# Output tiles of early batches: asked for, summed and stored at other slots of the expert turns, and unread TensorE matmuls in two gaps

### Which function is being tuned?

```python
mod = (_silu(c) @ wmod).reshape(8, 6, 1, -1)        # sa, ca, ga, sb, cb, gb
h = _layernorm(x) * (1 + ca) + sa
x = x + ga * attn(h, W)            # h + softmax(h K^T + causal) V
h = _layernorm(x) * (1 + cb) + sb
# sigmoid scores, 4 of 8 groups, 6 of 32 experts, weights sum to 2.5
for e in range(32):
    routed += combine[:, e] * ((silu(h @ g_e.T) * (h @ u_e.T)) @ dn_e.T)
x = x + gb * (routed + shared_expert(h))
```

### What does the change do?

SyncE asks for a turn's two tiles after the turn's fifth row load (k = 4) and no longer after its second (k = 1). VectorE's six steps on them move from k = 0..5 to k = 2..7. ScalarE stores them at k = 1, 2 of the next turn, and no longer at k = 6, 7 of the same one; for this the loop over pairs of turns is shifted by one turn, with the first and the last turn outside it. Between the attention stage's last products and the last batch's transposes, PE does 11 matmuls of 256 columns, and after the last block 34 of 128 columns; nobody reads them.

```diff
+            def summing_turn(b, half, ago):
+                q = HALF_TURNS * b + (FIRST_SUM + half)
+                begin_turn(q)
+                for k in range(XG):
+                    one(XG * q + k, q, k)
+                    in_turn(b, half, k, ago)
...
-            with eng.Fori(0, SUMMED) as b:
-                for half in range(HALF_TURNS):
-                    q = HALF_TURNS * b + (FIRST_SUM + half)
-                    begin_turn(q)
-                    for k in range(XG):
-                        one(XG * q + k, q, k)
-                        in_turn(b, half, k)
+            summing_turn(0, 0, None)
+            with eng.Fori(0, SUMMED - 1) as b:
+                summing_turn(b, 1, (b, 0))
+                summing_turn(b + 1, 0, (b, 1))
+            summing_turn(SUMMED - 1, 1, (SUMMED - 1, 0))
@@ load_tile (SyncE)
-                if k != 1:
+                if k != XG // 2:
                     return
@@ PE
+            def stay_awake(to, times):
+                for _ in range(times):
+                    mm(to[:, 0:D], ident[:], sdn_s[:, 0, :], start=True, stop=True)
@@ attention, last batch
                     turn_table(bank[6], range(1))
+                    stay_awake(bank[0], 11)
@@ after run_blocks on PE
+            for _ in range(34):
+                mm(bank[4][:, 0:P], ident[:], ident[:], start=True, stop=True)
@@ store_sums (ScalarE)
-                if k >= XG - TILES:
-                    j = k - (XG - TILES)
-                    act.wait_ge(out_ready, NT * b + (TILES * half + j + 1))
+                if ago and k in range(1, 1 + TILES):
+                    of, half_of = ago
+                    j = TILES * half_of + k - 1
+                    act.wait_ge(out_ready, NT * of + (j + 1))
                     apart(act)
-                    store_tile(act, NT * b + (TILES * half + j))
+                    store_tile(act, NT * of + j)
...
-            for j in range(NT):
-                act.wait_ge(out_ready, NT * SUMMED + j + 1)
-                store_tile(act, NT * SUMMED + j)
+            for n in range(NT * SUMMED - TILES, NT * SUMMED + NT):
+                act.wait_ge(out_ready, n + 1)
+                store_tile(act, n)
@@ sum_tiles (VectorE): halve, halve, pair_up, finish, gate and add, gate and add
-                if k == 0: ... k == 1: ... k == 2: ... k == 3: ... k == 4: ... k == 5: ...
+                if k == 2: ... k == 3: ... k == 4: ... k == 5: ... k == 6: ... k == 7: ...
```

More of the change, by code:

```diff
@@ L57, in build_adaln_block @@
     SUMMED = (BLOCKS // XG - FIRST_SUM) // HALF_TURNS
+    assert HALF_TURNS == 2
     assert NH == 2 and E == PADS * (FULL // XG - PAD_TURN) and E == 1 << 5 and P == 1 << 7
@@ L496, in last_rows_and_table, with load_tile @@
                 sp.wait_ge(table_loaded, 2)
-            def load_tile(b, half, k):
-                if k != 1:
+            def load_tile(b, half, k, ago):
+                if k != XG // 2:
                     return
@@ L1065, in copy_out, with store_sums @@
                 copy(yb[n], bank[6 + n % 2][:, 0:D]).then_inc(y_ready, 1)
-            def store_sums(b, half, k):
-                if k >= XG - TILES:
-                    j = k - (XG - TILES)
-                    act.wait_ge(out_ready, NT * b + (TILES * half + j + 1))
+            def store_sums(b, half, k, ago):
+                if ago and k in range(1, 1 + TILES):
+                    of, half_of = ago
+                    j = TILES * half_of + k - 1
+                    act.wait_ge(out_ready, NT * of + (j + 1))
                     apart(act)
-                    store_tile(act, NT * b + (TILES * half + j))
+                    store_tile(act, NT * of + j)
             run_blocks(act, [copy_out, copy_rows, copy_hidden, silu], [5, 0, 3, 1], 1, in_turn=store_sums)
-            for j in range(NT):
-                act.wait_ge(out_ready, NT * SUMMED + j + 1)
-                store_tile(act, NT * SUMMED + j)
+            for n in range(NT * SUMMED - TILES, NT * SUMMED + NT):
+                act.wait_ge(out_ready, n + 1)
+                store_tile(act, n)
             def store(n, k):
@@ L1569, in add_tile, with sum_tiles @@
                 v.tensor_tensor(tile, tile, total[j], ALU.add).then_inc(out_ready, 1)
-            def sum_tiles(b, half, k):
+            def sum_tiles(b, half, k, ago):
                 one, two = TILES * half, TILES * half + 1
-                if k == 0:
+                if k == 2:
                     halve(b, one)
-                elif k == 1:
+                elif k == 3:
                     halve(b, two)
-                elif k == 2:
+                elif k == 4:
                     pair_up(b, one)
                     pair_up(b, two)
-                elif k == 3:
+                elif k == 5:
                     finish(b, one)
                     finish(b, two)
-                elif k == 4:
+                elif k == 6:
                     gate_tile(b, one)
                     add_tile(b, one)
-                elif k == 5:
+                elif k == 7:
                     gate_tile(b, two)
```

### What does the profiler show before the change?

One profiled execution on the slowest core, in us unless ns is written; L12 is line 12 of the kernel. 1 busy time (PEld: TensorE's weight loads), 2 busy tenths in 40 slices (PEclk: granted clock), 3 DMA queues, 4 the chain that ended last, 5 costly groups with the idle time before them and its releaser, 6 DMA issues.

```text
span 727.5 us, 18618 instructions
## 1 busy us (share of the span) xinstructions
PE 671.5 (92%) x3390; PEld 528.6 (73%) x3391; DVE 414.9 (57%) x1489; ACT 376.3 (52%) x1179; POOL 418.1 (57%) x437
## 2 busy tenths in 40 slices
PE   5999999999999995999999989999998998989955
PEld 3665767666676754688788878888887877878844
DVE  5358787878787888556423223333264655645673
ACT  2454545353454532356666666666664655656630
POOL 1000276767676777777777776566564656545650
PEclk9999999999999998799999999999999999999986
DMA  5797032323232336766777775555687898787846
GB/s 177 272 354 235 27 121 103 122 96 124 100 120 104 121 120 206 279 210 212 229 247 238 244 246 172 180 179 180 220 302 248 267 325 285 241 270 222 286 167 224
DMA packets 85199, 146.82 MB, mean 202 GB/s; under 512 B 13827, under 2 KB 67485, under 8 KB 84896
## 3 DMA queue, kind: packets, MB, share of 16 engines
q1 hardware_dynamic: 60576, 87.02, 37.7%
q0 software_dynamic: 19968, 55.09, 20.4%
q10 hardware_dynamic: 4608, 4.20, 1.7%
HBM read 81.85 MB, written 68.59 MB: 207 GB/s over the span
## 4 chain that ended last, share of the span: by engine, by line
PE 59%; DMA 11%; DVE 9%; issue 7%; SPq 4%; ACT 2%; DVEq 1%; POOL 1%; POOLq 0%; ACTq 0%
PE bank L860 16%; PE bank L893 8%; DMA hT<-sorted_dram 7%; PE bank L688 7%; PE bank L849 4%; PE bank L695 3%; PE bank L652 3%; PE bank L642 3%; DMA y_dram<-h,place 3%; PE bank L753 3%; PE bank L729 2%; PE bank L872 2%; PE bank L812 2%; PE bank L669 2%; PE bank L904 1%
## 5 line engine op out<-in xcount | busy, mean ns | idle before, releaser
L591 POOL DMA_INDIRECT y_dram<-h,place x224 | 226.1, 1009 | 134.3 <-issue 69.3
L562 POOL DMA_INDIRECT sorted_dram<-late,pos x192 | 188.7, 983 | 153.9 <-issue 136.7
L860 PE MATMUL bank<-gu_s,V 128*128 x896 | 235.3, 385 | 0.7 <-ACT V L1045 0.7
L860 PEld LDWEIGHTS bank<-gu_s,V 128*128 128x128 f32 x896 | 153.8, 192 | 14.8 <-issue 1.1
L893 PE MATMUL bank<-dn_s,h2T 128*128 x448 | 134.4, 382 | 0.2 <-ACT h2T L1057 0.2
L1065 ACT COPY h<-bank 128x256 f32<-128x256 f32 x224 | 83.5, 373 | 76.5 <-PE bank L893 59.2
L1051 ACT ACTIVATE h2T<-bank 128x128 f32<-128x128 f32 x224 | 62.9, 281 | 62.7 <-PE bank L860 62.5
L893 PEld LDWEIGHTS bank<-dn_s,h2T 128*128 128x128 f32 x448 | 85.4, 191 | 12.6 <-issue 0.8
L1045 ACT COPY V<-bank 128x256 f32<-128x256 f32 x224 | 84.5, 378 | 10.7 <-PE bank L849 10.7
L872 PE MATMUL bank<-ident,h2T 128*128 128x128 f32 x224 | 62.3, 278 | 3.6 <-DVE h2T L1483 3.6
L1057 ACT COPY h2T<-bank 128x128 f32<-128x128 f32 x224 | 63.3, 283 | 2.1 <-PE bank L872 2.1
(11 more groups left out here) (187 smaller groups left out, 956.7 us busy)
## 6 DMA issues: line engine op xcount, KB each, us to landing
hT<-sorted_dram SPq DMA_DIRECT2D x84, 152.0 KB
KT<-sorted_dram SPq DMA_DIRECT2D x84, 152.0 KB
late<-y_dram SPq DMA_DIRECT2D x14, 768.0 KB
gu_s<-guT SPq DMA_DIRECT2D x2, 4096.0 KB, 28.2
shared<-y_dram SPq DMA_DIRECT2D x7, 768.0 KB, 5.5
ga_all<-y_dram SPq DMA_DIRECT2D x7, 768.0 KB
sorted_dram<-pad SPq DMA_DIRECT2D x33, 152.0 KB
V<-sorted_dram SPq DMA_DIRECT2D x28, 152.0 KB
```

The costliest lines, as they stand in the source:

```text
L562: g.indirect_dma_start(out=sorted_dram[:, :], out_offset=bass.IndirectOffsetOnAxis(ap=pos[p][:, t, j:j + 1].bitcast(U32), axis=0), in_=row ...
L591: g.indirect_dma_start(out=y_dram[:, :], out_offset=bass.IndirectOffsetOnAxis(ap=dest[n][:, 0:1].bitcast(U32), axis=0), in_=yb[n], in_offs ...
L860: last = mm(bank[2 + n % 2][:, 0:2 * I], xgT[n % 2][:, P * k:P * (k + 1)], gu_s[:, k, bass.ds(e, 1), :].rearrange("p a n -> p (a n)"), sta ...
```

### What were the times without the change?

| | before |
|---|---|
| median of the runs, us | 725.97 |
| profiled execution, us | 729.25 |
| its span, us | 727.5 |
| PE busy | 671.5 us, 92% |
| VectorE / ScalarE / GpSimd busy | 57% / 52% / 57% |
| mean granted clock of PE | 0.975 |
| GpSimd output scatter, L591 | x224, 1009 ns each |
| GpSimd row scatter, L562 | x192, 983 ns each |
| PE starts of successive blocks' up matmuls in a quiet stretch (chain) | 459.90, 461.52, 463.15 us |
| one down matmul of a block (L893, 256 columns, in two passes) | 0.43 us |
| PE idle on row loads (L849), 512 to 700 us | 10.1 us, in 6 waits, the longest 2.7 |
| VectorE's sum of the last tiles of the turn (L1569) awaited by ScalarE, same stretch | 5.9 us, in 6 waits |

### Faster or slower?

Faster: a run takes 1.3% less time than it did.

The kernel takes 718.09 us (median of four runs, 716.22 to 721.84) against 728.5 us for the kernel before in the same series; the ratio is 0.9871, with a 95% interval of 0.9827 to 0.9915. That is 1.3% faster, or 9.4 us of 728.5 (10.4 by the two medians); 711 us had been predicted.

The account below looks back on a forecast made before the run. PE was taken to bound the summing turns, where two turns should take 26.0 us but take 29.3. The sum was 726 - 13 - 1 - 1 = 711 us, 80% range 704 to 721.

Parts of the forecast that it names:

- the turns that also sum tiles: Summing turns: PE's wait for a late row load shrinks to almost nothing; 5 pairs of 3.3 us, 13 us counted.
- moving the stores: ScalarE's output stores: moving them removes waits that don't set PE's pace; no gain counted.
- The wait for scatters: Summing turns: SyncE issues a row load late, behind its wait for scatters and two tile loads; PE loses 3.3 us.
- The clock: Summing turns: a short stretch at the lower clock behind the row-load wait is part of the 3.3 us.
- Gap one: PE's 5.7 us idle before 287.18 us: eleven matmuls keep the clock up, saving 4 to 5 us of PE work; 1 counted.
- Gap two: Before the final sums: 34 matmuls fill 7.5 of 11.4 us; full clock saves at most 1.8 us, 1 counted.
- The way to a slower kernel: Summing turns: tile loads delay rows in every turn, twelve 3.3 us stalls replace five, about 745 us; slower by over 1%: 0.04.

### Why was the prediction right or wrong?

The whole change made the kernel 1.3% faster (ratio 0.9871, interval 0.9827 to 0.9915), 9.4 us, where 15 us had been forecast: 13 from the turns that also sum tiles, 1 from each of two gaps in PE's work. The direction and the place were right. The mechanism was not, and that the total came near is partly luck: the gain has another source than the one that was priced.

- **The main cause is the move of the output stores into the turn behind, with the shifted loop that goes with it.** With this alone, and the request for the tiles and VectorE's sums at their old slots (the unread matmuls left in), the kernel took 717.4 us (ratio 0.9871), against 718.1 us for the whole change. The forecast put it at nothing: moving the stores "takes away waits of ScalarE that don't set PE's pace". That is the step that failed. Before, two 128 KB stores left about 10 us into each summing turn, in every second turn while a row load for PE was on its way behind the two tile loads. That load left 8.8 us into the turn and needed 7.9 us, so it came 16.7 us after the turn's first up matmuls. PE turns those rows half a microsecond ahead of the up matmuls nine blocks on, at 9 x 1.625 - 0.5 = 14.1 us, so it waited up to 2.7 us, 10.1 us in all. With only the stores moved the load came 15.1 to 15.25 us into the turn, and PE waited 4.0 us for row loads, or 5.8 with a wait that the profile names no cause for.
- **How the stores did it is settled only in part.** With the stores one turn behind but still at k = 6, 7, beside that load, the kernel took 722.5 us (ratio 0.9948, 0.9909 to 0.9988), and the load took 7.8 us and not 6.8 to 7.0. So the stores do lengthen the load by sharing the DMA engines with it. This is worth 5 us by the medians, whose intervals overlap, and 1.5 us by the traces (blocks 128 to 223: 164.1 and 162.6 us, against 171.1 before). The Trainium skill, page "DMA: Bandwidth & Descriptors", section "Issuing engines are not separate DMA queues", says that DMAs started by the scalar, sync and gpsimd engines run on the same 16 DMA engines and interleave; the longer load agrees with it.
- **The rest came with the shifted loop or with ScalarE, and no run parts these two.** The load left 8.2 us into the turn and not 8.8. The traces put most of this down to SyncE: its register load at the turn's start came 1.03 to 1.29 us after the last row load before, behind a jump of the loop, and 0.58 us after it in the shifted loop, which gives 0.4 of these 0.6 us. PE also lost 2.0 us over six turns at the blocks where ScalarE stored, and lost none there once the stores were a turn behind. But ScalarE's long waits for the sum (5.9 us in six) were, in five of six, waits in which PE kept its pace, as the forecast said; what it missed is what the stores did otherwise.
- **The wait for scatters was not there.** The forecast said that SyncE issued the row load late, behind its wait for scatters and two tile loads. SyncE went from the row load ahead of the tiles to the first tile load in 0.97 to 1.11 us in every summing turn before, and the only waits of SyncE that the profile shows in that stretch are for VectorE's hidden values, 42.0 us before and 30.7 after. With the request alone put back to its old slot the kernel took 718.2 us, as with the whole change.
- **The late request has a worth of its own that this change hid.** With the sums one slot sooner and the late request it took 714.6 us with no row waits; with the early request and the same sums 717.5 us with 4.9 us of them, though the intervals of the two times overlap. In the whole change VectorE's gate and add at k = 7 run into its 0.88 us register load, PE waits for hidden values, and blocks 128 to 223 take 161.3 us in place of 156.6. These 4.7 us were not in the sum; they are more than the 3.2 us between the 13 forecast for these turns and the 9.8 seen.
- **The clock was read rightly as part of the loss.** The mean granted clock from 526 to 698 us was 0.98 before and 1.00 with the stores moved. An estimate from these figures: about 3 of the 172 us.
- **Gap one.** The forecast filled PE's 5.7 us of idle time ahead of 287 us with 11 unread matmuls, to keep the clock up and save 4 to 5 us of PE work, of which it counted 1. In the whole change they ended at 286.6 us and PE idled 0.83 us, but the clock fell all the same near 293 us, behind a further wait of 1.51 us in thinly used PE time. Block 0 started 2.1 us sooner. Over the seven traced kernels with these 11 matmuls the clock fell at 290 to 293 us, and block 0 started between 302.6 and 306.5 us, in two of them no sooner than the 305.5 us before. So what they save ahead of block 0 is 3 us at most and in some executions nothing.
- **Gap two.** The 34 unread matmuls after the last block took 7.75 us and 4.25 us of idle were left; the clock was at 0.50 when the final sums began, as the forecast had warned, and they took 10.20 us against 9.95. The 1 us was not there. The kernel before with both sets of unread matmuls and nothing else: 725.2 us, ratio 0.9976 (0.9939 to 1.0013), nothing that can be told from zero.
- **The way to a slower kernel**, a stall in every turn, 745 us, did not come: the tile and row loads fit side by side, with no row wait in any of these turns. Its price was also a little low: twelve stalls of 3.3 us in place of five add 23 us, to 724 us without the 13 us saved, which is 747.

### What carries over to other kernels?

Before a late transfer is put down to the queue in front of it, look at what its issuing engine did just before: here SyncE passed its eight checks on scatters without waiting, and the forecast never asked. Its register load at the turn's start, with the jump of the loop ahead of it, kept two row loads 4.2 us apart. Small transfers from another engine's queue belong in that account, as 256 KB of stores beside 1.5 MB of tile loads were worth between 1.5 and 5 us over a kernel. A move that also changes where a loop jumps wants a run with the loop changed alone; it is missing here. And work moved to the last slot of a loop body meets what every turn's start must do: leave the slot ahead of the register load empty on the engine that is nearly full.

### What did the runs show of the hardware?

The granted clock can fall without a long idle stretch just before: between the unread matmuls and the fall PE's two idle stretches were of 0.98 and, around the fall, 1.51 us. The windows of the kernel with only the stores moved, in the first gap (us of the window, busy us of PE, weight load, DVE, ACT, POOL, then granted clock, DMA share, GB/s):

```profile
285.00:288.00 3.00, 2.02 (x11) 1.38 (x9) 2.69 (x12) 0.94 (x2) 2.11 (x3) 1.00 0.88 281
288.00:290.00 2.00, 1.46 (x8) 0.60 (x6) 1.62 (x5) 1.50 (x4) 1.70 (x2) 0.98 1.10 418
290.00:292.00 2.00, 0.86 (x4) 0.86 (x5) 0.00 (x0) 1.09 (x2) 1.43 (x2) 0.50 1.03 378
```

PE had been busy for 5 of 5 us up to 285 us, then for 2.02 of 3 and 1.46 of 2 us, and dropped from 2.4 to 1.2 GHz at 290 us. In the whole change the same work kept the higher clock until near 293 us. Filling a gap right up to the wait that ends it was not enough here; what comes behind it was sparse too.
